# Gated feed-forward stage of a decoder: both halves of the gate-times-value product on VectorE, the output bias added earlier by GpSimd

**Profiler page.** How to read it: one execution, slowest core, us unless ns; L and a number is a source line. 1 busy time by engine, 2 the same in 40 slices (tenths; PEclk the granted TensorE clock), 3 DMA queues, 4 the chain that set the end, 5 groups by cost and what they waited for, 6 DMA issues and landing times.

```text
span 259.6 us, 4323 instructions; the slowest of 8 cores (253.7 to 259.6 us)
## 1 busy us (share of the span) xinstructions
PE 226.7 (87%) x1448; PEld 145.9 (56%) x1448; DVE 175.6 (68%) x450; ACT 121.5 (47%) x289; POOL 68.4 (26%) x91
## 2 busy tenths in 40 slices
PE   6669999999999998978899889989999999973662
PEld 6233455465544547957787778978566444442131
DVE  0283667667657871784388666798796876769983
ACT  2043455446465666477333144243354465554450
POOL 3040407216201000230375031466314600012111
PEclk9786999999999999999999999999999999999555
DMA  5899996000040009300000000000004000000001
GB/s 145 208 262 333 306 311 213 1 3 0 0 164 0 4 0 353 135 0 3 0 1 4 0 0 3 0 3 0 0 0 177 9 0 3 0 0 3 1 0 40
DMA packets 9365, 17.43 MB, mean 67 GB/s; under 512 B 4256, under 2 KB 6560, under 8 KB 8320
## 3 DMA queue, kind: packets, MB, share of 16 engines
q1 hardware_dynamic: 9344, 17.16, 20.8%
HBM read 16.89 MB, written 0.26 MB: 66 GB/s over the span
## 4 chain that ended last, share of the span: by engine, by line
PE 65%; DVE 15%; issue 7%; POOL 5%; ACT 4%; DMA 2%; SPq 0%; POOLq 0%; DVEq 0%; ACTq 0%
PE bank L556 15%; PE bank L565 8%; PE bank L589 6%; PE bank L729 3%; PE bank L464 3%; PE bank L634 3%; PE bank L521 3%; PE bank L525 3%; PE bank L596 3%; DMA w_self<-in_self_qkv 2%; PE bank L694 2%; POOL kdiag L1360 2%; PE bank L652 2%; PE bank L584 1%; PE bank L647 1%
## 5 line engine op out<-in xcount | busy, mean ns | idle before, releaser
L1059 DVE TENSOR_REDUCE row_max<-bank 128x4 f32<-128x512 f32 x48 | 33.0, 688 | 19.3 <-PE bank L556 17.9
L556 PE MATMUL bank<-kdiag,qkT 64*128 64x512 f32 x80 | 44.8, 653 | 0.3 <-issue 0.2
L842 ACT ACTIVATE probs<-shifted 128x512 f32<-128x512 f32 x48 | 30.3, 631 | 25.1 <-DVE shifted L1067 24.5
L1067 DVE TENSOR_TENSOR shifted<-bank,row_max 128x512 f32<-128x512 f32 x48 | 33.2, 691 | 4.2
L851 ACT COPY probsT<-bank 128x256 f32<-128x256 f32 x96 | 30.5, 370 | 6.8 <-PE bank L565 6.1
L565 PE MATMUL bank<-ident,probs 128*128 128x128 f32 x192 | 30.8, 283 | 0.0
L1375 POOL TENSOR_TENSOR rs<-var,minus_half 128x1 f32<-128x1 f32 x12 | 6.6, 547 | 90.5 <-DVE var L1127 90.5
L565 PEld LDWEIGHTS bank<-ident,probs 128*128 128x128 f32 x192 | 21.3, 143 | 8.5 <-issue 7.2
L859 ACT COPY ov_sb<-bank 128x128 f32<-128x128 f32 x40 | 10.6, 266 | 20.3 <-PE bank L589 19.5
L1360 POOL TENSOR_TENSOR kdiag<-qkT,cross_mask 128x512 f32<-128x512 f32 x16 | 17.2, 1106 | 3.1 <-ACT qkT L810 3.1
L589 PE MATMUL bank<-probsT,v_cross 128*32 128x128 f32 x256 | 15.3, 284 | 2.0 <-ACT probsT L851 1.7
(11 more groups left out here) (206 smaller groups left out, 436.8 us busy)
## 6 DMA issues: line engine op xcount, KB each, us to landing
raw<-in_lat_o SPq DMA_DIRECT2D x1, 2048.0 KB, 17.4
w_lora_w<-in_lora_w SPq DMA_DIRECT2D x1, 1280.0 KB, 19.4
raw<-in_lat_kv SPq DMA_DIRECT2D x1, 1024.0 KB, 8.9
w_lora_w<-in_lat_q SPq DMA_DIRECT2D x1, 1024.0 KB, 11.2
w_lora_w<-in_lora_w SPq DMA_DIRECT2D x1, 1024.0 KB, 4.9
raw<-in_bit_gate SPq DMA_DIRECT2D x1, 1024.0 KB, 6.0
raw<-in_bit_val SPq DMA_DIRECT2D x1, 1024.0 KB, 8.5
raw<-in_bit_out SPq DMA_DIRECT2D x1, 1024.0 KB, 11.7
```

Source lines behind the costliest of these rows:

```text
L556: mm = pe.matmul(sbank[:, :], qkT[rows, s, g * 2 // ph.groups, :], keys.rearrange("p h t -> p (h t)"), start=not ph.causal, stop=True)
L842: nc.scalar.activation(probs[:, g % 2, :, :], shifted[:, g % 2, :, :], ACT.Exp, scale=float(ph.scale)).then_inc(sem["p_exp"], 1)
L1059: V.tensor_reduce(row_max[:, g % 2, :], s_bank[g % 2][:, :].rearrange("p (h t) -> p h t", h=HG), AX_X, ALU.max).then_inc(sem["row_max"], 1)
L1067: V.tensor_tensor(shifted[:, g % 2, :, :], s_bank[g % 2][:, :].rearrange("p (h t) -> p h t", h=HG), bc(row_max[:, g % 2, :], 2, T), ALU.su ...
```

**Starting point.**

| what | us |
|---|---|
| time, median of 3 runs (lowest, highest) | 262.42 (260.67, 263.43) |
| profiled execution, span of its slowest core (core 3) | 259.6 |
| spans of its 8 cores | 253.7 to 259.6 |
| VectorE busy in the span | 175.6 (68%) |
| TensorE matmul busy in the span | 226.7 (87%) |
| GpSimd busy in the span | 68.4 (26%) |
| L1131, 256 columns, at 229.04 and at 253.84 us | 0.41 each |
| L1216, 256 columns, at 229.76 us, GpSimd's L1332 running from 229.59 us for 0.73 us | 0.42 |
| L919 on ScalarE for both halves of the first sequence, from 245.47 us | 1.32 |

**Computes.**

```python
def _layernorm(x, axis=-1, eps=1e-05):
    m = jnp.mean(x, axis=axis, keepdims=True)
    v = jnp.var(x, axis=axis, keepdims=True)
    return (x - m) / jnp.sqrt(v + eps)
...
        def bit_linear(x, w, b):
            gamma_x = jnp.clip(jnp.max(jnp.abs(x), axis=-1, keepdims=True), 1e-05, None)
            scale_x = 127.0 / gamma_x
            x_dq = jnp.clip(jnp.round(x * scale_x), -128.0, 127.0) / scale_x
...
            gamma_w = jnp.clip(jnp.mean(jnp.abs(w)), 1e-05, None)
            w_dq = jnp.clip(jnp.round(w / gamma_w), -1.0, 1.0) * gamma_w
...
        gate = jax.nn.silu(bit_linear(x, gate_w, gate_b))
        val = bit_linear(x, val_w, val_b)
        return bit_linear(gate * val, out_w, out_b)
...
    x = _layernorm(x + _L1_ffn_ref(x, ...), axis=-1)
```

**Change tried.** The product of gate and value is made by VectorE for both halves of the columns, as two operations of 512 columns, and the largest magnitude waits on one semaphore counted to two. GpSimd no longer takes part in it. GpSimd's addition of the output bias to x for the second sequence stands at the head of that sequence's line in place of near its end; for the first sequence it stays. In the second sequence's stage VectorE's first half of the product comes just ahead of the second half, behind the first rounding step of the first sequence.

```diff
--- before.py
+++ after.py
@@ -120,9 +120,9 @@
     ">quant2 >quant3 PO6 PV7 >xqT PO7",
 
     "GV0 <oT0 gate0 gate1 residual value0 GV1 GV2 <y <stats <var value1 <xn >quant0 >quant1 >quant2 >quant3 "
-    "GV3 >xqT hidden0 hidden1 >hidden0 hscale0 hscale1",
-
-    "GV0 GV1 GV2 GV3 gate0 gate1 value0 value1 <round0 hidden1 <round1 <hT0 <hT1 hscale0 hscale1 residual "
+    "GV3 >xqT hidden0 hidden1 hscale0 hscale1",
+
+    "residual GV0 GV1 GV2 GV3 gate0 gate1 value0 value1 <round0 hidden0 hidden1 <round1 <hT0 <hT1 hscale0 hscale1 "
     "round0 <y round1 hT0 <stats <var hT1 <xn y stats var xn",
 ]
 
@@ -185,7 +185,7 @@
             ph.signals(xT_ps=1, xT_sb=1, ru_ps=1, route=19, spread=4, r_exp=1, zT_ps=2, zT_sb=2, h_ps=2, h0=2, d_ps=2,
                        h1=2, h_weighted=4, h_mixed=2, a_ps=1, a_weighted=1, z2T_sb=1, part_ready=1)
         if ph.kind == "bit":
-            ph.signals(quant=8, xqT_ps=1, xqT_sb=1, gv_ps=4, gpre=2, silu=2, val=2, h_first=1, h_ready=1, hquant=5,
+            ph.signals(quant=8, xqT_ps=1, xqT_sb=1, gv_ps=4, gpre=2, silu=2, val=2, h_ready=2, hquant=5,
                        h_round=2, hq_ready=2, hT_ps=2, hT_sb=2)
     lora, cross1 = phases[2], phases[4]
 
@@ -1260,17 +1260,15 @@
 
                 def hidden(s, q, ph=ph):
 
-                    if q:
-                        cols = slice(512, 1024)
-                        dve.wait_ge(sem["silu"], ph.at("silu", s, q))
-                        dve.wait_ge(sem["val"], ph.at("val", s, q))
-                        V.tensor_tensor(hid[s][:, cols], g_act[s][:, cols], val[s][:, cols],
-                                        ALU.mult).then_inc(sem["h_ready"], 1)
+                    cols = slice(q * 512, (q + 1) * 512)
+                    dve.wait_ge(sem["silu"], ph.at("silu", s, q))
+                    dve.wait_ge(sem["val"], ph.at("val", s, q))
+                    V.tensor_tensor(hid[s][:, cols], g_act[s][:, cols], val[s][:, cols],
+                                    ALU.mult).then_inc(sem["h_ready"], 1)
 
                 def hidden_scale(s, part, ph=ph):
                     if part == 0:
                         dve.wait_ge(sem["h_ready"], ph.at("h_ready", s))
-                        dve.wait_ge(sem["h_first"], ph.at("h_first", s))
                         scale(s, 0, q2, hid[s][:, :], "hquant")
                     else:
                         for k in (1, 2, 3):
@@ -1398,13 +1396,6 @@
                     P.tensor_tensor(h_mix[s][:, half, :], h_mix[s][:, half, :], h_tmp[s][:, half, :],
                                     ALU.add).then_inc(sem["h_mixed"], 1)
 
-                def hidden(s, q, ph=ph):
-                    if q == 0:
-                        pool.wait_ge(sem["silu"], ph.at("silu", s, q))
-                        pool.wait_ge(sem["val"], ph.at("val", s, q))
-                        P.tensor_tensor(hid[s][:, 0:512], g_act[s][:, 0:512], val[s][:, 0:512],
-                                        ALU.mult).then_inc(sem["h_first"], 1)
-
                 def vl_and_residual(s, vl=vl, residual=residual):
                     vl(s)
                     residual(s)
@@ -1412,8 +1403,7 @@
                 steps[ph.index] = {
                     {"lora": "xT", "cross": "qT"}.get(ph.kind, "v"): residual, "qk": qk_step, "q": qk_step,
                     "kx": kx_step, "kT" if ph.kind == "cross" else "qkT": kT_step, "down": down, "var": var_step,
-                    "norm": norm, "vl": vl_and_residual, "Q": Q, "residual": residual, "D": mix_hidden,
-                    "hidden": hidden}
+                    "norm": norm, "vl": vl_and_residual, "Q": Q, "residual": residual, "D": mix_hidden}
             walk(phases, steps)
```

**Effect.**

| | before | after |
|---|---|---|
| median of 12 runs, us | 262.66 | 261.21 |
| span of its slowest core (core 3 in both), us | 259.6 | 258.8 |
| VectorE busy in that span, us | 175.6 | 174.7 |
| GpSimd busy in that span, us | 68.4 | 65.8 |
| from the first L1252 of the last stage to the end of the last L1131, us | 23.70 | 22.82 |

What follows compares the result with a forecast made beforehand. The prediction took VectorE to bound the last stage from 233.8 us to near 251 us. Added 1.24 us less 2.09 us given back made -0.85 us on 262.42, so about 261.6 us, range 260.0 to 263.1.

Steps and rivals of the forecast that it cites:

- the stretch is bound by VectorE: Last stage, from 233.8 us to the rounding near 251 us: a microsecond of VectorE's time counts in full.
- the chain of waits before runs through VectorE almost without a gap: Kernel before, from 233.8 us: the waits were said to run through VectorE until the rounding near 251 us.
- Normalisation of x, 0.93 us given back: VectorE's normalisation beside GpSimd's first product: 1.34 us there against 0.41 us elsewhere, so 0.93 us given back.
- Rounding, 0.64 us given back: VectorE's rounding step beside GpSimd's second product: 1.05 us against 0.41 us later, so 0.64 us given back.
- The second sequence's product, 0.52 us given back: VectorE's product beside GpSimd's bias addition: 1.21 us against 0.69 us, so 0.52 us given back.
- Two products at 0.62 us each: Two added 512-column products on VectorE, each 0.62 us behind another operation, 0.69 us undisturbed: +1.24 us.
- The bias addition harmless at its new time: GpSimd's addition from about 238.3 us for 0.7 to 0.9 us, ending as the scaling of x begins: nothing charged.
- The way to end slower, at 263.6 us: Long records not GpSimd's doing, or moved addition holds scaling of x as long; VectorE pays for both products: 263.6 us.
- The gate and value products of the second sequence on TensorE 0.9 us earlier: TensorE's gate and value products start 0.9 us earlier, VectorE's reads of them only 0.3 us earlier.
- The remark that 0.85 us is less than the runs of one kernel differ by: On the whole time: the forecast gain, 0.3% of 262.42 us, is smaller than the differences between runs of one kernel.

**Why the prediction was right.**

The prediction was 261.6 us, 0.85 us faster; the measured median is 261.21 us against 262.66, a ratio of 0.9943 (0.9917 to 0.9968). The main cause is that VectorE is the engine that sets the end in the last stage, and that three of its operations stood still while GpSimd worked on SBUF. Removing GpSimd's two products and getting its bias addition out of the way gave back 2.07 us there (0.93, 0.62 and 0.52 by the lengths of the records), and the two products cost VectorE 1.20 us. The stretch from the first gate read-out to the end of the last normalisation went from 23.70 to 22.82 us. With GpSimd kept just as busy, on products that nobody reads and with its bias addition late again, the same VectorE program took 24.91 us: the time went to the collision, not to any wait for data.

The records also tell standing still from running slowly, as far as the ends of GpSimd's records can be trusted. Before, the three VectorE operations ran beside GpSimd's for 1.19, 0.77 and 0.66 us, and after GpSimd's record ended they still needed 0.15 of an undisturbed 0.41 us, 0.28 of 0.43 and 0.55 of 0.69. So at most 0.26, 0.15 and 0.14 us of their work was done beside GpSimd.

The prediction counted its 0.85 us from a median of 262.42 us, and the twelve runs gave 262.66. What bears the mechanism out is the stretch, 0.88 us shorter where 0.85 was summed; that 261.6 lies so near to 261.21 is partly luck, as the whole time fell by more than the stretch explains.

Point by point:

- That the stretch is bound by VectorE, so that its time counts in full: right in effect. The normalisation, these roundings and the products have no idle time ahead of them before or after, and with each part moved alone the stretch changed by what the records of VectorE changed, within 0.02 us. That the chain of waits before runs through VectorE almost without a gap was misread: 1.28 us of it (245.71 to 246.99 us) goes through GpSimd's second product. It did no harm: beside GpSimd products that nobody reads, and with nothing to wait for from GpSimd, VectorE's program had the same long records.
- Normalisation of x, 0.93 us given back: right. It took 1.34 us beside GpSimd's product and 0.41 us without it, also with the first sequence's product moved alone, where the stretch took 23.38 us.
- Rounding, 0.64 us given back: measured 1.05 to 0.43 us, 0.62.
- The second sequence's product, 0.52 us given back: right. With the bias addition moved alone it fell from 1.21 to 0.68 us and the stretch to 23.18 us.
- Two products at 0.62 us each: a pair takes 1.29 us and a single one 0.69, so the second costs 0.60, with two of them 1.20 in place of 1.24.
- The bias addition harmless at its new time: right. It ran from 238.40 to 239.12 us, beside a maximum of one input (0.42 us, as elsewhere) and one-column steps; the next operation that could have stood still, the scaling of x, began at 239.38. The margin was 0.26 us.
- The way to end slower, at 263.6 us: it did not happen. It named two conditions at one price, and the price (262.42 + 1.24, so 263.7) fits the first alone, that GpSimd costs nothing. Had only the moved addition held the scaling of x by another 0.52 us, the sum would have been 1.24 - 1.57 = -0.33 us, about 262.1 (an estimate from the same rows).
- The gate and value products of the second sequence on TensorE 0.9 us earlier: counted from the start of the stretch they began 0.93 to 0.94 us earlier on six cores (7.18 in place of 8.11 us) and 1.05 us earlier on the slowest, where the transposes ahead of them took 0.29 in place of 0.40 us. The 0.1 us bought nothing: VectorE's next gate read-out began 9.41 or 9.42 us into the stretch on both kinds of core (9.74 or 9.75 before).
- Not said in the prediction: how the gain divides. The first product's move is worth 0.32 us and the bias addition's new time 0.52. The second product's own move is worth next to nothing: moved alone it gave 0.55 us, and 0.52 of that is the bias addition, which then ran early by itself; its 0.62 us back from the rounding is paid out again for the product. So a move of the bias addition alone, with both products left on GpSimd, already gives 0.52 of the 0.88 us.
- The remark that 0.85 us is less than the runs of one kernel differ by holds for single runs (eleven of the twelve before lie between 260.67 and 263.78 us), but with this many runs a side the interval excludes 1.

What stays open: the median fell by 1.5 us, and the stretch explains 0.88 of it. Its interval reaches down to 0.8 us, so 0.88 is inside it, near its edge. Ahead of the stretch the profiled executions agree: on the slowest core it began at 233.76 and 233.81 us. Whether the other 0.6 us is anything but scatter was not settled. One thing that can move an end by as much is known: a core whose last output products ran at 2.4 GHz in place of 1.2 ended 0.8 us sooner, in 3 of the 48 core profiles of the six kernels, and the timed runs have no profile that would show how often it fell on their slowest core.

That GpSimd's work and certain VectorE operations exclude each other is what the Trainium skill states on its page "SBUF — State Buffer", section "SBUF: two separate sides": the two engines share a pair of ports that is locked for a whole instruction, and the one that comes second blocks. The traces agree: a normalisation that started 0.07 us behind GpSimd's 1.26 us product ended 0.15 us behind it. The same section names the VectorE operations that need the pair: those in a mode that uses two ports, and, against a GpSimd operation that reads SBUF, those with two inputs in SBUF. On the second kind the traces agree. The two-input product was held (1.21 for 0.69 us); a read-out of a bank, with one input in PSUM, was not, as it took 1.43 us for a pair in part beside GpSimd's product before, and 1.40 us with GpSimd idle after. Whether the normalisation and the rounding, which have one input each, ran in such a mode is shown by no row; that they were held is.

**What to carry to other kernels.**

Where an engine that sets the end has records of one operation at several lengths, look at what the other engines did during the long ones before anything else: here three GpSimd operations of 1.26, 1.27 and 0.91 us made VectorE stand still for 0.93, 0.62 and 0.52 us, in operations that used none of their results. Work given to GpSimd should be priced at nearly the whole time for which it overlaps a VectorE operation of the kinds held here (a normalisation, a rounding and a two-input product, all from SBUF to SBUF): 0.93 of 1.19 us, 0.62 of 0.77 and 0.52 of 0.66. It cost at most 0.03 us beside bank read-outs, and nothing beside single-input maxima and one-column steps. The first thing to try is another time for GpSimd's work, which gave 0.52 us here without moving any arithmetic; moving it to VectorE pays only where the time lost beside it exceeds what it costs there (0.93 against 0.6 us for one product, 0.62 against 0.6 for the other).

**What the runs showed of the hardware beside this.**

The hold works in both directions. The clearest case lies in an earlier stage of the kernel before, where a GpSimd operation started 0.16 us behind a long VectorE one, both on SBUF:

```profile
204.63 1.22 DVE L1088 TENSOR_SCALAR w_self<-raw 128x2048 bf16<-128x2048 f32 x1
204.79 1.64 POOL L1341 TENSOR_TENSOR qk<-rot_a,rot_b 128x256 f32<-128x256 f32 x1 [1.82 <-DVE rot_b L1017]
```

The same GpSimd operation took 0.73 us at 183.47 us, so it lost 0.91 us, and it ended 0.58 us behind VectorE's. The bias addition fits: it took 0.91 us where it started while the rounding was still running on VectorE, and 0.72 us at a quiet time.

The length of the stretch is not set by VectorE alone at its very end. In the kernel with the bias addition moved alone, two cores (1 and 6) had a stretch of 22.36 and 22.35 us in place of 23.18, with the VectorE operations at the same lengths within 0.03 us; in the kernel with the second sequence's product moved alone, core 0 had 22.33 in place of 23.15. Busy times and granted clock (PEclk) of core 1 over the last output products:

```profile
core 1: us, PE busy (x) PEld busy (x) DVE busy (x) ACT busy (x) POOL busy (x), PEclk, DMA share, GB/s
246.00:250.00 4.00, 2.88 (x18) 1.46 (x16) 3.17 (x11) 2.66 (x5) 0.00 (x0) 0.65 0.00 0
250.00:252.00 2.00, 1.60 (x12) 0.85 (x12) 1.27 (x7) 1.02 (x2) 0.55 (x1) 1.00 0.00 0
```

Core 0 of the same execution (bias addition alone), over the same products:

```profile
244.00:248.00 4.00, 2.73 (x19) 1.59 (x20) 3.16 (x10) 2.44 (x5) 0.00 (x0) 0.65 0.00 0
248.00:250.30 2.30, 2.18 (x11) 1.06 (x9) 0.84 (x5) 0.80 (x2) 0.55 (x1) 0.50 0.00 0
```

TensorE ran the last products at the full 2.4 GHz on core 1 and at 1.2 GHz on core 0, and the eight products of the second sequence (L625) took 1.25 against 1.87 us (1.04 us on the other two cores named). On all eight cores of the kernels before and after, these last products ran at 1.2 GHz (1.86 or 1.87 us), so this plays no part in the difference of these two executions. But 0.83 us, as much as the whole change, depends on it. The rows do not say why: in the four microseconds of each first row, TensorE was busy for 2.88 us on core 1 and for 2.73 us on core 0, both at a granted clock of 0.65.
